# Attention value products of each half's two narrowest steps, made in one run from one ring slot

## The chip, the cores and the metric

The kernel runs on one core of one Trainium2 chip. The metric is the device time of one execution in microseconds (us). The kernel before takes 613.49 us (median of 3 runs, 612.75 to 614.45). The engines are TensorE (PE, with its weight loads listed as PEld), VectorE (DVE), ScalarE (ACT), GpSimd (POOL) and SyncE (SP, which issues the DMAs).

## The reference, cut to what matters

One transformer block with adaptive layer norm: causal attention, then a mixture of experts. Only the attention is touched.

```
B, S, H = 2, 1024, 256 ; 16 heads of 16
scores = einsum("bnqd,bnkd->bnqk", q, k) * scale
scores = where(causal, -inf, scores)
attn   = softmax(scores)
out    = einsum("bnqk,bnkd->bnqd", attn, v)
x      = x + ga * (out @ W_out.T + b_out)
# then: layer norm, gate (top 4 of 16 experts), 16 experts, shared expert
```

## The kernel before

**Repetitions.** Attention is done in NIT = 8 repetitions n = 0 to 7, each for four heads (HG) of one batch. A repetition has two halves of 512 queries (qc), and walks over NS = 12 steps s. A step is one tile of 128 keys against the queries of its half that may see it. Steps 0 to 3 are the first half, with 512, 384, 256 and 128 query columns. Steps 4 to 11 are the second half: five of 512 columns, then 384 (step 9), 256 (step 10) and 128 (step 11). The steps on the diagonal are 0 to 3 and 8 to 11.

**A step's way through the engines.** PE makes the scores S(s) of four heads into one of three PSUM banks, in one to four pieces (`scores`, L2303). ACT takes the exponential into the ring of chances `Pr` (L1491). On a diagonal step POOL then zeroes the part above the diagonal in two instructions, each behind a small `tick` (L1292, L1294). PE then makes the value products P(s) into one PSUM bank `pvb`: four matmuls, each over a quarter of the array's columns, side by side (`products`, L2287; float32, so that the trace lists 8 for one step). The ring has two slots, so ACT's exponential of step s waits until P(s-2) is done (L1489). After the last step of a half ACT copies `pvb` out (`evict`, L1423), PE transposes the copy (`turn_out`, L2272), and DVE takes a reciprocal and a product from that (L1740, L1743).

**The other work between them.** The row maxima that the softmax of repetition n+1 needs are found while repetition n runs. They come in 38 units U0 to U37 (`score_unit`, L2182 for the causal mask and L2185 for the products), each into one of three banks, which DVE reduces (L1609). A unit has to wait until the unit three before it has been reduced: `m_red`, in `score_unit`. The order matters in two places. After U10 DVE has the maxima of the first half, and rounds them into parts in four instructions (L1717, L1719, L1722, L1724); after U37 it does the same for the second half, with one more (L1709). All these instructions, the reductions and L1740 and L1743 stand in one order in DVE's queue. The parts are transposed on PE (L2157), copied by DVE (L1731) and sent by SP into the rows of `Qs` (L796). The scores of a half wait for that DMA (`aug_in`). The last repetition, n = 7, has no units.

**The order on PE.** It is a list, `ORDER`, made from costs per column; P(s-1) follows the last piece of S(s):

```
        if first + n == HG:
            order.append(("products", s - 1))
```

Two stretches of it matter here.

- *Site A*, in the first half: S(3), U10, **P(2)**, turn_out (not at n = 0), S(4,0), U11, S(4,1), U12, S(4,2), U13, S(4,3), U14, **P(3)**, S(5,0), U15, and so on.
- *Site B*, where one repetition ends and the next begins: S(11), U37, **P(10)**, then of the next repetition S(0,0), U0, U1, S(0,1), U2, S(0,2), U3, S(0,3), U4, **P(11)**, S(1,0), and so on. There are seven such borders.

Late work of the attention's end is put between: from n = 4 on transposes, projections and router steps (`LATE_PE`, `LATE_ACT`, `LATE_POOL`), in site A of n = 4 and 5 transposes of the attention's output (L2318) that need a PSUM bank which ACT and DVE read (L1427, L1743).

Of the kernel before, what the change touches and what calls it, by code (L numbers as in the profile page):

```python
# [15 lines left out]
P = 128  # L16
# [5 lines left out]
CH = 512  # L22
NC = T // CH
TPC = CH // P
HG = 4
# [50 lines left out]
SLOTS = 3  # L76
# [35 lines left out]
def packed(widths):  # L112
# [4 lines left out]
        groups += [(i, j, n) for j in range(0, HG, n)]  # L117
    return groups


UNIT_GROUPS = packed([w for _, _, _, w in ROWS])
HEAD_GROUPS = packed([step_width(_s) for _s in range(NS)])
# [248 lines left out]
def program(nc, x, wqk, bqk, wv, bv, wout, bout, cT, wmod, wgate, wsh, wexp, qkd, modrows, hTd, xd, padd, zd, wd, out):  # L371
    with ExitStack() as ctx:
# [458 lines left out]
        def _(sp):  # L831
# [56 lines left out]
            def load_turned(c):  # L888
                if c < 2:
                    sp.wait_ge(e_ps, (NIT - 1) * HEADS)  # L890
                    sp.wait_ge(pv_done, (NIT - 1) * NS)
                else:
                    sp.wait_ge(s_ps, FC * (c - 1))
                sp.wait_ge(hT_out[c], 32)
                sp.dma_start(SX[c % 2][:, :, :], hTd[c].rearrange("p (k n) -> p k n", k=KH)).then_inc(sx_in[c % 2], 16)
# [31 lines left out]
            def load_words(k):  # L927

                if k == 0:

                    sp.wait_ge(staged_v[LAST_SLOT], 16 * (1 + (NIT - 1) // SLOTS))
                if k in (3, 6):
                    sp.wait_ge(e_ps, (5 + k // 3) * HEADS)
                    sp.wait_ge(pv_done, (5 + k // 3) * NS)
                place_free(k)
                raw, words = (Wshraw[k], wsh[:, k * SHALF:(k + 1) * SHALF]) if k < NSH else (Wraw[PLACE[k]], wexp[k - NSH])
                sp.dma_start(raw[:, :], words).then_inc(w_raw[k], 16)
# [24 lines left out]
            def body(n, at, first, last):  # L962
# [50 lines left out]
                if n + SLOTS - 1 < NIT:  # L1013

                    sp.wait_ge(e_ps, n * HEADS + 1)
                    sp.wait_ge(pv_done, n * NS + 1)
                    stage(n + (SLOTS - 1), (slot + SLOTS - 1) % SLOTS)
                    stage_values(n + (SLOTS - 1), (slot + SLOTS - 1) % SLOTS)
                if not last:
# [87 lines left out]
        def _(pool):  # L1107
# [174 lines left out]
            def body(n, at, first, last):  # L1282
                if n == -1:
                    return
                for s in range(NS):
                    if on_diagonal(s):
                        for pair in range(HG // 2):
                            k = masked_before(s) + pair

                            pool.wait_ge(exp_done, n * (EXP * HEADS) + EXP * (group_of(HEAD_GROUPS, s, 2 * pair + 1) + 1))  # L1290

                            nc.gpsimd.tensor_tensor(tick[:, k:k + 1], ident[:, 0:1], ident[:, 0:1], ALU.mult)  # L1292
                            v = Pr[(2 * s + pair) % 4][:, :, 0:P]
                            nc.gpsimd.affine_select(out=v, in_=v, compare_op=ALU.is_ge, fill=0.0, base=0,  # L1294
                                                    pattern=[[0, 2], [1, P]], channel_multiplier=-1).then_inc(masked, 1)
                    for piece in LATE_POOL.get((n, s), ()):
                        work(piece)
                    for k in PRE_POOL.get((n, s), ()):
                        split_item(k)
# [23 lines left out]
        def _(act):  # L1323
# [93 lines left out]

            def evict(o, qc):

                act.wait_ge(pv_done, (o - qc) * (NS // 2) + (TPC if qc == 0 else NS))  # L1420
                if o >= 2:
                    act.wait_ge(oT_ps, o - 1)
                nc.scalar.activation(OT[qc][:, :], pvb, ACT.Copy).then_inc(ot_ready, 1)  # L1423
# [30 lines left out]
            def rows_high(c):  # L1454

                act.wait_ge(sx_in[c % 2], 16 * (c // 2 + 1))
                if c == 1:
                    act.wait_ge(pv_done, NIT * NS)
                if c >= 2:
                    act.wait_ge(s_ps, FC * (c - 1))  # L1460
                nc.scalar.activation(XH[c % 2][:, :, :], SX[c % 2][:, :, :], ACT.Copy).then_inc(sx_high, 1)
# [16 lines left out]
            def body(n, at, first, last):  # L1478
# [6 lines left out]
                for p, (s, j, heads) in enumerate(HEAD_GROUPS):  # L1485
                    w = step_width(s)
                    act.wait_ge(e_ps, n * HEADS + (p + 1))
                    if j == 0 and not (n == 0 and s < 2):
                        act.wait_ge(pv_done, n * NS + (s - 1))  # L1489
                    first = HG * (s % 2) + j  # L1490
                    nc.scalar.activation(Prall[:, first:first + heads, 0:w],  # L1491
                                         ebank[(n * HEADS + p) % RING][:, 0:heads * w].rearrange("p (j w) -> p j w", w=w),
                                         ACT.Exp, scale=SCALE).then_inc(exp_done, EXP)
                    if j <= 1 < j + heads:
                        for piece in LATE_ACT.get((n, s), ()):
                            work(piece)
                    if j + heads == HG:
                        if s == 0 and n:
                            evict(n * 2 - 1, 1)
                        if s == TPC:  # L1500
                            evict(n * 2, 0)
# [3 lines left out]
            def s_gates(c, f):  # L1505
                i, n = FC * c + f, FEATS[f]
                act.wait_ge(s_ps, i + 1)
                if i >= 2:
                    act.wait_ge(s_mult, i - 1)
                else:  # L1510
                    act.wait_ge(pv_done, NIT * NS)
                nc.scalar.activation(s_gate[i % 2][0:n, :], s_up[i % 2][0][0:n, :], ACT.Silu).then_inc(s_silu, 1)

            def s_round(c, f):
# [623 lines left out]
        def _(pe):  # L2138
# [133 lines left out]
                    ins = nc.tensor.transpose(tb[:, t * P:(t + 1) * P], OT[o % 2][:, t * P:(t + 1) * P], ident[:, :])  # L2272
                ins.then_inc(oT_ps, 1)

            def products(n, slot, s):

                qc, kt = STEPS[s]
                q0 = max(0, kt - TPC * qc) * P
                w = CH - q0
                if on_diagonal(s):  # L2280
                    pe.wait_ge(masked, n * NMASK + masked_before(s + 1))
                else:
                    pe.wait_ge(exp_done, n * (EXP * HEADS) + EXP * (group_of(HEAD_GROUPS, s, HG - 1) + 1))
                if kt == 0 and (n or qc):
                    pe.wait_ge(ot_ready, n * 2 + qc)
                for j in range(HG):
                    ins = nc.tensor.matmul(pvb[32 * j:32 * j + 32, q0:CH], Vst[slot][:, kt, 32 * j:32 * j + 32],  # L2287
                                           Pr[(2 * s + j // 2) % 4][:, j % 2, 0:w],
                                           start=(kt == 0), stop=(kt == TPC * (qc + 1) - 1), skip_group_check=True)
                ins.then_inc(pv_done, 1)  # L2290

            def scores(n, slot, turn, p):
# [113 lines left out]
            def body(n, at, first, last):  # L2406
# [9 lines left out]
                for what, i in ORDER:  # L2416
# [4 lines left out]
                    if what == "products":  # L2421
# [3 lines left out]
                            turn_max_waits(n, 1)  # L2425
                        if i == 5 and not last:
                            turn_max_waits(n + 1, 0)
                        if i >= 0:
                            products(n, slot, i)
                        elif n:  # L2430
                            products(n - 1, at(-1)[0], NS - 1)
                    if what == "max" and (i == 1 or not last):
                        turn_max()
                    if what == "out" and (not last if i == 0 else n):
# [4 lines left out]
                        for piece in LATE_PE.get((n, i), ()):  # L2439
                            work(piece)  # L2440
            attention(body)
            products(NIT - 1, (NIT - 1) % SLOTS, NS - 1)
            pe.wait_ge(exp_done, NIT * EXP * HEADS)

            def s_multiply(c, f):
# [224 lines left out]
```

## Time and profile before

| what | value |
|---|---|
| time, median of 3 runs | 613.49 us (612.75 to 614.45) |
| time of the profiled execution | 611.76 us |
| its span, first to last instruction | 610.0 us |
| attention, first to last value product | 79.5 to 353.5 us |
| PE busy | 563.1 us (92%) |
| DVE busy | 464.7 us (76%) |
| ACT busy | 365.5 us (60%) |
| POOL busy | 341.4 us (56%) |
| value products, L2287 | 82.5 us, x768 |
| mean granted clock of PE | 0.981 |

Busy PE time is modelled, as matmuls are pipelined. How long PE really takes for a piece of work is read from the starts of it and of what follows. A note in brackets behind a row of a timeline says how long the engine was idle before it, and what ended that.

### The profile page before, as it was taken

The numbers are of one execution on the slowest core, as the hardware profiler recorded it, in microseconds if no ns is written. First come the engines' busy times: TensorE is split into PE (matmuls) and PEld (weight loads), VectorE is DVE, ScalarE is ACT, GpSimd is POOL, SyncE is SP. The second block draws the span as 40 slices with busy tenths as digits, with TensorE's granted clock in tenths as the row PEclk, the third lists the DMA queues.
The fourth block names the chain that finished last, engine by engine and source line by source line (L and its number), as shares of the span: only waits on it lengthen the run. The fifth ranks groups of instructions, "written<-read, shape, count | busy, mean of one in ns | idle before, by whom it ended". The sixth has DMA issues, their size and how long they took to land. (4 is left out here: it accounts for less than half of the span.)

```text
span 610.0 us, 13427 instructions
## 1 busy us (share of the span) xinstructions
PE 563.1 (92%) x3923; PEld 384.9 (63%) x3923; DVE 464.7 (76%) x1324; ACT 365.5 (60%) x797; POOL 341.4 (56%) x646
## 2 busy tenths in 40 slices
PE   8998999899999899899987898899999999999975
PEld 7896634334343444444343376787899999999971
DVE  5858988878888768778948459898976676767647
ACT  4765576667666556545857663464566666666650
POOL 5005662646567455855648786784256555565550
PEclk9979999999999999999999979999999999999997
DMA  8479579884638281852215143667994444444886
GB/s 292 112 189 252 154 176 219 217 192 98 159 89 239 96 212 63 180 189 77 84 53 183 65 157 116 219 215 215 400 382 129 141 131 137 133 134 143 324 294 212
DMA packets 65887, 107.92 MB, mean 177 GB/s; under 512 B 13705, under 2 KB 52377, under 8 KB 64026
## 3 DMA queue, kind: packets, MB, share of 16 engines
q1 hardware_dynamic: 58954, 87.93, 49.5%
q0 software_dynamic: 6864, 19.15, 8.1%
q8 instruction: 34, 0.56, 0.4%
q14 instruction: 35, 0.29, 0.2%
HBM read 60.90 MB, written 43.88 MB: 172 GB/s over the span
## 5 line engine op out<-in xcount | busy, mean ns | idle before, releaser
L1491 ACT ACTIVATE Pr<-bank 128x512 f32<-128x512 f32 (+1 forms) x304 | 157.8, 580 | 96.4 <-PE bank L2303 92.5
L1609 DVE TENSOR_REDUCE mxA<-bank 128x1 f32<-128x384 f32 (+3 forms) x176 | 104.3, 633 | 25.8 <-PE bank L2185 25.7
L1315 POOL DMA_INDIRECT expert_rows<-Y,YIX x79 | 77.9, 986 | 72.0 <-ACT Y L1556 67.3
L2303 PE MATMUL bank<-Qs,Ks 99*128 99x512 bf16 (+3 forms) x384 | 111.0, 330 | 5.5 <-DMA Qs<-MT 2.6
L2185 PE MATMUL bank<-Ks,Qs 96*128 96x512 bf16 (+3 forms) x384 | 110.2, 326 | 2.4 <-DVE mxB L1609 1.9
L1609 DVE TENSOR_REDUCE mxB<-bank 128x1 f32<-128x512 f32 x128 | 81.9, 680 | 12.8 <-PE bank L2185 12.8
L2287 PE MATMUL bank<-Pr,Vst 128*32 128x512 f32 (+3 forms) x768 | 82.5, 502 | 6.0 <-POOL Pr L1294 4.9
L1292 POOL TENSOR_TENSOR tick<-ident 128x1 f32<-128x1 f32 x128 | 25.6, 200 | 98.2 <-ACT Pr L1491 98.0
L1244 POOL DMA_INDIRECT chosen_rows<-Hx,pos x64 | 67.5, 1055 | 19.9 <-issue 18.4
L2555 PE MATMUL bank<-W,xh 128*128 x316 | 78.0, 328 | 0.7 <-issue 0.7
L2303 PEld LDWEIGHTS bank<-Qs,Ks 99*128 99x128 bf16 x384 | 34.0, 98 | 52.7 <-ACT Pr L1491 31.2
L2089 DVE TENSOR_TENSOR act_a<-bank,sg 128x176 f32<-128x176 f32 x79 | 26.9, 341 | 41.3 <-ACT sg L1540 31.7
L2185 PEld LDWEIGHTS bank<-Ks,Qs 96*128 96x128 bf16 x384 | 36.1, 98 | 30.8 <-DVE mxB L1609 6.8
L1294 POOL TENSOR_SCALAR_AFFINE_SELECT Pr<-Pr 128x256 f32<-128x256 f32 x128 | 53.3, 416 | 0.0
L2555 PEld LDWEIGHTS bank<-W,xh 128*128 128x128 f32 x316 | 52.0, 188 | 1.8 <-issue 1.3
L2555 PE MATMUL bank<-W,xl 128*128 x158 | 51.1, 323 | 0.0
L1540 ACT ACTIVATE sg<-bank 128x176 f32<-128x176 f32 x79 | 25.1, 318 | 41.1 <-PE bank L2555 41.1
L2182 PE MATMUL bank<-mask,identb 128*128 128x128 bf16 (+2 forms) x176 | 43.3, 246 | 4.8 <-DVE mxA L1609 2.3
L1556 ACT ACTIVATE Y<-bank,IW 128x256 f32<-128x256 f32 x79 | 37.6, 476 | 14.0 <-PE bank L2584 12.1
L2287 PEld LDWEIGHTS bank<-Pr,Vst 128*32 128x32 f32 x768 | 15.3, 108 | 32.6 <-issue 18.3
L2459 PE MATMUL bank<-XH,W 128*128 128x512 f32 (+1 forms) x96 | 32.5, 405 | 3.2 <-DVE s_act L2027 3.2
L2097 DVE TENSOR_TENSOR al<-bank,ah 128x256 fp32r<-128x256 f32 x79 | 32.7, 415 | 1.0 <-ACT ah L1546 1.0
(256 smaller groups left out, 1271.6 us busy)
## 6 DMA issues: line engine op xcount, KB each, us to landing
G<-chosen_rows SPq DMA_DIRECT2D x79, 134.0 KB
W<-expert_words SPq DMA_DIRECT2D x7, 1088.0 KB, 8.2
qk_parts<-AP SPq DMA_DIRECT2D x32, 192.0 KB, 3.0
Z<-expert_rows SPq DMA_DIRECT2D x12, 512.0 KB, 5.7
Wraw<-in_wexp SPq DMA_DIRECT2D x9, 608.0 KB, 5.4
SA<-in_wexp SPq DMA_DIRECT2D x7, 608.0 KB, 4.5
Vst<-Vall SPq DMA_DIRECT2D x8, 512.0 KB
expert_words<-SH SPq DMA_DIRECT2D x7, 480.0 KB, 3.9
```

Of the source, the lines that this page charges most:

```text
L1244: nc.gpsimd.indirect_dma_start(out=xd, out_offset=bass.IndirectOffsetOnAxis(ap=pos[:, c * TPC + t, j:j + 1], axis=0), in_=chosen(c)[:, t, ...
L1294: nc.gpsimd.affine_select(out=v, in_=v, compare_op=ALU.is_ge, fill=0.0, base=0, pattern=[[0, 2], [1, P]], channel_multiplier=-1).then_inc( ...
L1315: nc.gpsimd.indirect_dma_start(out=zd, out_offset=bass.IndirectOffsetOnAxis(ap=YIX[:, b:b + 1], axis=0), in_=Y[b % YRING], in_offset=None) ...
L1491: nc.scalar.activation(Prall[:, first:first + heads, 0:w], ebank[(n * HEADS + p) % RING][:, 0:heads * w].rearrange("p (j w) -> p j w", w=w ...
L1556: nc.scalar.activation(Y[u % YRING], ybank[:, 0:H], ACT.Identity, scale=IW[:, u % IWRING, 1:2]).then_inc(y_read, 1)
L1609: nc.vector.tensor_reduce(dst, mbank[(n * UNITS + u) % RING][:, 0:heads * w].rearrange("p (j w) -> p j w", w=w), AX.X, ALU.max).then_inc(m ...
L2097: nc.vector.tensor_tensor(al[u % 2][:, :], abank[:, 0:2 * P], ah[u % 2][:, :].bitcast(F32), ALU.subtract).then_inc(al_done, 1)
L2182: nc.tensor.matmul(bank[:, :, w - P:w], identb[:, :], mask[:, :].unsqueeze(1).broadcast_to([P, heads, P]), start=True, stop=False, skip_gr ...
L2185: ins = nc.tensor.matmul(bank[:, j, :], Qs[slot][0:NPR, i // TPC, first + j, (i % TPC) * P:(i % TPC + 1) * P], Ks[slot][0:NPR, first + j, ...
L2287: ins = nc.tensor.matmul(pvb[32 * j:32 * j + 32, q0:CH], Vst[slot][:, kt, 32 * j:32 * j + 32], Pr[(2 * s + j // 2) % 4][:, j % 2, 0:w], st ...
L2303: ins = nc.tensor.matmul(ebank[(n * HEADS + p) % RING][:, j * w:(j + 1) * w], Ks[slot][0:NAUG, first + j, kt * P:(kt + 1) * P], Qs[slot][0 ...
L2555: ins = nc.tensor.matmul(ubank[u % 2][:, 0:2 * EI], x_part[u % 2][:, k * P:(k + 1) * P], words(u, first + k * 2 * EI, 2 * EI), start=(k == ...
```

## The change

The chances of a step of 128 columns are put behind those of the step before it, in the same ring slot: 256 and 128 columns fit into 512. So steps 2 and 3 share a slot, and steps 10 and 11. The ring is counted in groups of steps (`V_GROUPS`: ten of them), and products are made group by group. P(2) and P(3) are issued together at the place where P(3) was, and P(10) and P(11) together where P(11) was. `pv_done` counts ten for a repetition in place of twelve; ACT's exponential waits only at a group's first step, for the group before the last. `ORDER` is the same list.

```diff
+V_GROUPS = value_groups()      # [0] [1] [2,3] [4] [5] [6] [7] [8] [9] [10,11]
+NV = len(V_GROUPS)
+V_OF = {s: g for g, steps in enumerate(V_GROUPS) for s in steps}
+V_AT = {s: sum(step_width(t) for t in steps if t < s) for steps in V_GROUPS for s in steps}
+V_HALF = V_OF[TPC]
...
-                            v = Pr[(2 * s + pair) % 4][:, :, 0:P]
+                            v = Pr[(2 * V_OF[s] + pair) % 4][:, :, V_AT[s]:V_AT[s] + P]
...
-                act.wait_ge(pv_done, (o - qc) * (NS // 2) + (TPC if qc == 0 else NS))
+                act.wait_ge(pv_done, (o - qc) // 2 * NV + (V_HALF if qc == 0 else NV))
...
-                    if j == 0 and not (n == 0 and s < 2):
-                        act.wait_ge(pv_done, n * NS + (s - 1))
-                    first = HG * (s % 2) + j
-                    nc.scalar.activation(Prall[:, first:first + heads, 0:w],
+                    g = V_OF[s]
+                    if j == 0 and s == V_GROUPS[g][0] and not (n == 0 and g < 2):
+                        act.wait_ge(pv_done, n * NV + (g - 1))
+                    first = HG * (g % 2) + j
+                    nc.scalar.activation(Prall[:, first:first + heads, V_AT[s]:V_AT[s] + w],
...
-            def products(n, slot, s):
+            def products(n, slot, g):
+                for s in V_GROUPS[g]:
...
+                    for j in range(HG):
+                        ins = nc.tensor.matmul(pvb[32 * j:32 * j + 32, q0:CH], Vst[slot][:, kt, 32 * j:32 * j + 32],
+                                               Pr[(2 * g + j // 2) % 4][:, j % 2, V_AT[s]:V_AT[s] + w],
+                                               start=(kt == 0), stop=(kt == TPC * (qc + 1) - 1), skip_group_check=True)
                 ins.then_inc(pv_done, 1)
...
-                        if i >= 0:
-                            products(n, slot, i)
-                        elif n:
-                            products(n - 1, at(-1)[0], NS - 1)
+                        if i >= 0 and i == V_GROUPS[V_OF[i]][-1]:
+                            products(n, slot, V_OF[i])
+                        if i < 0 and n:
+                            products(n - 1, at(-1)[0], NV - 1)
```

Elsewhere NS becomes NV in the waits on `pv_done`: SP's three (L891, L934, L1016) and ACT's two at the end of attention.

## Rows read from the trace of the kernel before

**Rows 1.** Windows, n = 2 to 3: us, then busy us (count) of each engine, PEclk, DMA share, GB/s.
```profile
145.00:180.00 35.00, 33.78 (x254) 14.08 (x250) 29.41 (x63) 22.94 (x45) 21.92 (x64) 1.00 0.51 132
```
**Rows 2.** Waits, whole span: us in total, times, longest us.
```profile
ACT Pr L1491 <- PE bank L2303: 92.5, 92, 4.2
...
PE bank L2287 <- POOL Pr L1294: 4.9, 3, 3.0
...
PE bank L2303 <- DMA Qs<-MT: 2.6, 3, 1.2
...
PE bank L2182 <- DVE mxA L1609: 2.3, 5, 0.6
```
**Rows 3.** Timeline of PE, site A of n = 2: start us, us, instruction, [idle before].
```profile
145.44 0.38 PE L2185 MATMUL bank<-Ks,Qs 96*128 96x512 bf16 x1
145.75 0.64 PE L2287 MATMUL bank<-Pr,Vst 128*32 128x256 f32 x8
146.32 0.66 PE L2272 MATMUL bank<-ident,OT 128*128 128x128 f32 x4
...
147.03 0.38 PE L2185 MATMUL bank<-Ks,Qs 96*128 96x512 bf16 x1
147.25 0.38 PE L2303 MATMUL bank<-Qs,Ks 99*128 99x512 bf16 x1
...
148.90 0.39 PE L2185 MATMUL bank<-Ks,Qs 96*128 96x512 bf16 x1 [0.39 <-DVE mxB L1609]
149.22 0.43 PE L2287 MATMUL bank<-Pr,Vst 128*32 128x128 f32 x8
149.57 0.39 PE L2303 MATMUL bank<-Qs,Ks 99*128 99x512 bf16 x1
```
**Rows 4.** Timeline of DVE, the same site.
```profile
145.86 0.69 DVE L1609 TENSOR_REDUCE mxA<-bank 128x1 f32<-128x512 f32 x1 [0.60 <-PE bank L2185]
...
147.44 0.17 DVE L1724 TENSOR_TENSOR MP<-mr,MP 128x16 bf16<-128x16 f32 x1
147.53 0.25 DVE L1740 RECIPROCAL R<-bank 128x16 f32<-128x16 f32 x1
...
148.16 2.47 DVE L1609 TENSOR_REDUCE mxB<-bank 128x1 f32<-128x512 f32 x4
...
153.29 0.69 DVE L1609 TENSOR_REDUCE mxB<-bank 128x1 f32<-128x512 f32 x1 [0.27 <-PE bank L2185]
```
**Rows 5.** Timeline of PE, site B between n = 2 and 3.
```profile
170.25 0.23 PE L2182 MATMUL bank<-mask,identb 128*128 128x128 bf16 x1 [0.44 <-DVE mxA L1609]
...
171.17 0.43 PE L2287 MATMUL bank<-Pr,Vst 128*32 128x128 f32 x8
```
**Rows 6.** Timeline of DVE, the same border.
```profile
167.41 0.69 DVE L1609 TENSOR_REDUCE mxA<-bank 128x1 f32<-128x512 f32 x1 [0.60 <-PE bank L2185]
...
169.51 4.33 DVE L1609 TENSOR_REDUCE mxA<-bank 128x4 f32<-128x512 f32 x8
```
**Rows 7.** Timeline of PE, site A of n = 4.
```profile
209.12 0.63 PE L2272 MATMUL bank<-ident,OT 128*128 128x128 f32 x4 [0.47 <-ACT AT L1427]
210.56 0.66 PE L2318 MATMUL bank<-ident,AP 128*128 128x128 f32 x4 [0.81 <-DVE AP L1743]
```
**Rows 8.** Timeline of PE, border of n = 5 and 6, and U17 of n = 6.
```profile
275.86 1.93 PE L2352 MATMUL bank<-Wg,hv 128*128 128x16 f32 x16 [0.58 <-ACT hv L1434]
...
291.79 0.39 PE L2185 MATMUL bank<-Ks,Qs 96*128 96x512 bf16 x1 [0.29 <-DVE mxB L1609]
```
**Rows 9.** Timeline of PE, n = 7 after S(4).
```profile
324.75 0.39 PE L2303 MATMUL bank<-Qs,Ks 99*128 99x512 bf16 x1 [0.31 <-ACT Pr L1491]
...
326.17 0.20 PE L2363 MATMUL bank<-SEL,tri 128*128 128x64 f16 x1 [0.67 <-DVE SEL L1809]
```
**Rows 10.** Windows around two waits of PE, columns as in rows 1.
```profile
115.00:118.00 3.00, 1.79 (x10) 0.74 (x9) 2.20 (x8) 1.04 (x3) 2.59 (x5) 1.00 0.38 86
...
351.40:354.00 2.60, 1.80 (x17) 0.54 (x18) 2.53 (x7) 0.02 (x1) 2.42 (x5) 0.50 0.00 0
```

More of the change, by code:

```diff
@@ L118, in packed, with value_groups @@
     return groups
+def value_groups():
+    groups = []
+    for s in range(NS):
+        if step_width(s) == P:
+            groups[-1].append(s)
+        else:
+            groups.append([s])
+    return groups
+V_GROUPS = value_groups()
[3 more added lines that the diff above has]
+V_HALF = V_OF[TPC]
+assert NV % 2 == 0
 UNIT_GROUPS = packed([w for _, _, _, w in ROWS])
@@ L890, in load_turned @@
                     sp.wait_ge(e_ps, (NIT - 1) * HEADS)
-                    sp.wait_ge(pv_done, (NIT - 1) * NS)
+                    sp.wait_ge(pv_done, (NIT - 1) * NV)
                 else:
@@ L933, in load_words @@
                     sp.wait_ge(e_ps, (5 + k // 3) * HEADS)
-                    sp.wait_ge(pv_done, (5 + k // 3) * NS)
+                    sp.wait_ge(pv_done, (5 + k // 3) * NV)
                 place_free(k)
@@ L1015, in body @@
                     sp.wait_ge(e_ps, n * HEADS + 1)
-                    sp.wait_ge(pv_done, n * NS + 1)
+                    sp.wait_ge(pv_done, n * NV + 1)
                     stage(n + (SLOTS - 1), (slot + SLOTS - 1) % SLOTS)
@@ L1457, in rows_high @@
                 if c == 1:
-                    act.wait_ge(pv_done, NIT * NS)
+                    act.wait_ge(pv_done, NIT * NV)
                 if c >= 2:
@@ L1510, in s_gates @@
                 else:
[L1511 removed]
+                    act.wait_ge(pv_done, NIT * NV)
                 nc.scalar.activation(s_gate[i % 2][0:n, :], s_up[i % 2][0][0:n, :], ACT.Silu).then_inc(s_silu, 1)
@@ L2273, in turn_out @@
                 ins.then_inc(oT_ps, 1)
-            def products(n, slot, s):
[L2277 to L2289, printed above, removed]
+            def products(n, slot, g):
+                for s in V_GROUPS[g]:
+                    qc, kt = STEPS[s]
+                    q0 = max(0, kt - TPC * qc) * P
+                    w = CH - q0
+                    if on_diagonal(s):
+                        pe.wait_ge(masked, n * NMASK + masked_before(s + 1))
+                    else:
+                        pe.wait_ge(exp_done, n * (EXP * HEADS) + EXP * (group_of(HEAD_GROUPS, s, HG - 1) + 1))
+                    if kt == 0 and (n or qc):
+                        pe.wait_ge(ot_ready, n * 2 + qc)
+                    for j in range(HG):
+                        ins = nc.tensor.matmul(pvb[32 * j:32 * j + 32, q0:CH], Vst[slot][:, kt, 32 * j:32 * j + 32],
+                                               Pr[(2 * g + j // 2) % 4][:, j % 2, V_AT[s]:V_AT[s] + w],
+                                               start=(kt == 0), stop=(kt == TPC * (qc + 1) - 1), skip_group_check=True)
                 ins.then_inc(pv_done, 1)
@@ L2441, in _ @@
             attention(body)
-            products(NIT - 1, (NIT - 1) % SLOTS, NS - 1)
+            products(NIT - 1, (NIT - 1) % SLOTS, NV - 1)
             pe.wait_ge(exp_done, NIT * EXP * HEADS)
```

## The prediction

> **What bounds the kernel now.** I read the windows over the attention first. In a plain stretch PE is busy for 33.78 of 35.00 us and DVE for 29.41, at a granted clock of 1.00 [rows 1]: PE sets the pace there, and DVE is close enough behind to hold it in places. So the next view is the waits, for what PE waits on [rows 2]: five times on a reduction of `mxA` before L2182, three times on the `Qs<-MT` DMA, three times on a mask of POOL. ACT, by contrast, waits 92 times on PE's scores, 92.5 us in all; the `pv_done` waits that the change loosens are not what holds it. Last come the timelines of PE and DVE over the two places where a product moves, repetition by repetition. There the reader is to see one thing: what PE waits for between the old place of the 256-column product and its new one, and where that wait's chain begins.
>
> **A run of products, priced.** At site A P(2) takes from 145.75 to 146.32, 0.57 us until the next start; P(3) takes from 149.22 to 149.57, 0.35 [rows 3]. 128 columns more are thus 0.22 us, and 0.35 - 0.22 = 0.13 is a run's fixed part. On the way in, P(2) starts 0.31 after U10 began, where a unit is otherwise followed after 0.22 (147.03 to 147.25): 0.09 more [rows 3]. So a run that goes away saves up to 0.22, and P(2) joined to P(3) lengthens that run by 0.57 - 0.13 = 0.44 at the least, 0.57 at the most (if the two steps do not overlap at all). Each pass of the four matmuls has a small change-over that I do not split off; I take 0.46, near the lower end, because the weights of the second step can be loaded during the first as they are within a step. If PE never waited, 16 merged runs (two in each of 8 repetitions) would bring 16 x (0.57 + 0.09 - 0.46) = 16 x 0.20 = 3.2 us.
>
> **Site A, n = 2 and 3.** After P(2) come the transposes, three pieces of S(4) with U11 to U13, a fourth piece, and then U14, which starts only at 148.90 after an idle 0.39 [rows 3]. It needs U11's bank, and DVE reduces U11 first in the four from 148.16 on, 2.47 / 4 = 0.62 each: 148.78 [rows 4]. Why so late? DVE's chain starts with U10's reduction at 145.86, for which DVE had been idle 0.60, waiting for PE. Behind it stand the rounding of the maxima, the reciprocal and the product, up to 148.16; the reciprocal at 147.53 follows the rounding's last instruction at 147.44 with no idle time noted, so DVE is not held up by PE's transposes there. So U14 hangs on U10, which stands *before* P(2) and is not moved. Taking P(2) out between them brings PE to U14 earlier by 0.57 + 0.09 = 0.66, and U14 still starts at 148.90: the wait grows by 0.66. P(2) was work done in the shadow of that chain. Its 0.46 now stands behind U14, where PE is the pace-setter: DVE is idle again, waiting for PE, at 153.29 [rows 4], and no wait of PE stands between U14 and the next border that could swallow it. So +0.46 at n = 2, and the same pattern at n = 3 (U14 at 179.80).
>
> **Site B, the borders up to 4 to 5.** The same shape: DVE reduces U37 at 167.41, after 0.60 idle; rounds; and starts on U0 only at 169.51, in a block of eight of 0.54 each [rows 6]. U3 needs U0's bank, and PE waits 0.44 for it at 170.25 [rows 5]. P(10) lies between U37 and U3, in the shadow; in the new kernel it joins P(11) at 171.17, behind it. +0.46. The waits view counts five such waits on `mxA` [rows 2]: borders 0-1, 1-2, 2-3, 3-4 and 4-5.
>
> **Site A, other repetitions.** At n = 0 and 1 PE waits behind P(2) for the DMA that brings the maxima's parts, before S(4): two of the three such waits, 2.6 in all and the longest 1.2 [rows 2]; the third is at n = 6. That DMA hangs on a transpose that comes before S(2), so it too does not come earlier: +0.46 each, but at n = 1 traffic in the queues may hold the landing where it is and take back what site A and the border before it cost. Bounds for that 0 to -0.9; I take -0.1, as the same three DMAs are issued only after DVE's copy, which moves along. At n = 4 and 5 the transposes behind P(2) wait 0.47 for a copy of ACT, then L2318 waits 0.81 for DVE's product [rows 7]; both chains start before or beside P(2): +0.46 each.
>
> **n = 6 and 7.** At border 5-6 P(10) is followed by the router's logits, which wait 0.58 for ACT [rows 8], so P(10) is covered there too; behind it DVE, with the router's steps between its reductions, has some slack. Bounds 0 and 0.46; I take 0.3. At site A of n = 6 U17 waits 0.29 for DVE just behind P(3) (idle as modelled; from start to start it is more) [rows 8]: PE's delay is taken out of that wait, 0. At border 6-7 and in n = 7 there are no units; S(0) and S(4) go at ACT's pace, one piece for each exponential. P(2) of n = 7 gives up one of the three waits on POOL's masks, but the last piece of S(4) waits 0.31 for ACT at 324.75 and the step behind P(3) for DVE at 326.17, 0.67 idle [rows 9]: neither gain nor loss. The last two products end attention behind POOL's masks, the longest wait of the three, 3.0 [rows 2], in either order: 0.
>
> **Edits at nothing.** POOL's masks and ACT's exponentials keep their sizes and only write at another column. The exponentials of steps 3 and 11 lose a wait, and those of 4 and 0 get an older one; ACT waits for scores anyway. No wait is added on SP or POOL, and what their thresholds on `pv_done` stand for is the same product as before (the first of a repetition, or all of it). `evict` still follows the last product of its half, 0.46 later with PE.
>
> **The sum.** Site A n = 0 to 5: 6 x 0.46 = 2.8. Borders 0-1 to 4-5: 5 x 0.46 = 2.3. Border 5-6: 0.3. n = 1: -0.1. Together +5.3 us. The stages behind attention are started by PE and shift with it. The profiled execution took 611.76 (span 610.0 and 1.76 around it), so 617.1 for it; the runs' median lies 1.73 above the profiled one, so I predict **618.8**.
>
> **Rivals.**
> *The switches decide.* If the waits at U14, U3 and behind the DMA do not grow, only the saved fixed parts are left, 3.2 us: 610.3, faster. The place is DVE's queue at site A: the reciprocal and product behind the rounding need PE's transposes, which come 0.66 earlier now. If DVE in truth waited there for PE, U11's reduction and with it U14 would move up. It decides from the point where DVE is idle before the reciprocal; the timeline shows none, and site B has no such instruction at all. Chance 0.06.
> *The loss is given back.* Each later wait of PE on something that does not move with PE (the DMA at n = 1, ACT and DVE with late work at n = 4 to 6) takes some out. If n = 4 to 6 and n = 1 lose nothing, what is left is sites A of n = 0, 2, 3 and borders 1-2 to 3-4: 6 x 0.46 = 2.8, less up to half again of that in DVE's busy stretches: 1.4, 614.9. For it: late waits are there. Against it: DVE is idle for PE again within 5 us of U14. Chance 0.10.
> *The clock falls.* The wait of 1.2 before S(4) of n = 1 stands [rows 2] in a window at 1.00, while after the 3.0 us wait at the end of n = 7 the window shows 0.50, the lower of its two levels, 1.2 GHz [rows 10]. The new waits are about 0.4 + 0.7 = 1.1, and at n = 4 and 5 two follow each other (1.1 and 0.8 within 2 us). Should the clock fall there, a stretch like that of 351.40, 2.60 us at half speed, costs 1.3; at two places 2.6: 621.4. Chance 0.06.
> The Trainium skill, page "TensorE: Matmul & The Clock Gate", section "HAM oscillation", speaks against the change here: idle gaps between bursts of matmuls let the clock be gated, so that the next burst starts slow. The window with the 1.2 wait does not bear that out for waits of this length; the one behind 3.0 us does.
>
> **How the numbers follow.** My forecast has 0.78. Its own range: with 0.44 a site, no loss at border 5-6 and -0.9 at n = 1, 11 x 0.44 - 0.9 = +3.9, 617.4; with 0.57 at 12 places +6.8, 620.3; the runs themselves lie 0.7 below to 1.0 above their median. The range reaches down to cover most of the second rival and up towards the third: 615.6 to 621.0. A measurement can tell 0.3% from no change, 1.84 us. Faster: 0.06, the first rival. Within: 0.10, the second. Slower: 0.84.
>
> **What would show it.** PE's wait before U14 at n = 2 and 3 grown from 0.39 to about 1.05, before U3 at the borders from 0.44 to about 1.1, before S(4) at n = 1 from 1.2 to about 1.9; U10 to U14 and U37 to U3 as far apart as now; joined runs of about 0.81 us from start to the next; a repetition longer by 0.9. It is wrong if U14 or U3 comes earlier after U10 or U37 than now, if the joined run is much shorter, or if PE's other waits in a repetition shrink by what these grow.

## The result, and the profile after

| what | before | after |
|---|---|---|
| time, median | 613.12 us (610.56 to 614.45, 4 runs) | 624.54 us (618.91 to 628.56, 4 runs) |
| ratio to before, 95% interval | | 1.0152 [1.0101, 1.0203] |
| time of the profiled execution | 611.76 us | 625.74 us |
| its span | 610.0 us | 624.0 us |
| mean granted clock of PE | 0.981 | 0.967 |

The change makes the kernel slower. Ratios, here and below, leave out an execution more than 1.5% above its kernel's fastest (here 628.56). A second series, with 6 runs of the changed kernel, gave 1.0234 [1.0185, 1.0283]. The forecast, 618.8 us, had the direction and missed the size: the median lies above the range's upper end of 621.0. The profiled executions differ by 14.0 us, where the sum had 5.3.

**The cover, as it was forecast.** PE at site A of n = 2 in the kernel after (start us, us, instruction, idle before); it answers to [rows 3]:

```profile
149.10 0.38 PE L2204 MATMUL bank<-Ks,Qs 96*128 96x512 bf16 x1
149.32 0.60 PE L2291 MATMUL bank<-ident,OT 128*128 128x128 f32 x4
150.27 0.39 PE L2323 MATMUL bank<-Qs,Ks 99*128 99x512 bf16 x1 [0.35 <-DMA Qs<-MT]
...
152.56 0.39 PE L2204 MATMUL bank<-Ks,Qs 96*128 96x512 bf16 x1 [0.58 <-DVE mxB L1628]
152.88 0.86 PE L2307 MATMUL bank<-Pr,Vst 128*32 128x256 f32 x16
153.67 0.39 PE L2323 MATMUL bank<-Qs,Ks 99*128 99x512 bf16 x1
```

The reader is to compare two distances. U10 to U14 is 152.56 - 149.10 = 3.46 us, and before it was 148.90 - 145.44 = 3.46 [rows 3]: taking P(2) out from between moved U14 by nothing. PE now idles 0.35 + 0.58 = 0.93 there, in two waits, in place of 0.39. And the joined run behind U14 takes 153.67 - 152.88 = 0.79, where P(3) alone took 0.35 [rows 3]: 0.44 longer.

The border between n = 2 and 3 has the same shape, with the wait before U3 at 1.11 where it was 0.44 [rows 5]. U37 to U3 is 174.35 - 171.09 = 3.26 us. U37 of the kernel before, then the rows after:

```profile
167.00 0.38 PE L2185 MATMUL bank<-Ks,Qs 96*128 96x512 bf16 x1
```

```profile
171.09 0.38 PE L2204 MATMUL bank<-Ks,Qs 96*128 96x512 bf16 x1
...
174.35 0.23 PE L2201 MATMUL bank<-mask,identb 128*128 128x128 bf16 x1 [1.11 <-DVE mxA L1628]
...
175.27 0.86 PE L2307 MATMUL bank<-Pr,Vst 128*32 128x256 f32 x16
176.06 0.34 PE L2323 MATMUL bank<-Qs,Ks 99*128 99x384 bf16 x1
```

Before it was 170.25 - 167.00 = 3.25, with 170.25 from [rows 5].

DVE at site A of n = 2 in the kernel after says why U14 stayed: U10's reduction still waits for PE's scores and starts 0.42 after U10 as before [rows 4], and U11's block follows 2.30 behind it as before.

```profile
149.52 0.69 DVE L1628 TENSOR_REDUCE mxA<-bank 128x1 f32<-128x512 f32 x1 [0.60 <-PE bank L2204]
...
151.82 2.48 DVE L1628 TENSOR_REDUCE mxB<-bank 128x1 f32<-128x512 f32 x4
```

**What came on top: the clock.** Windows of the kernel after (us, busy us and count of PE, PEld, DVE, ACT, POOL, then PEclk, DMA share, GB/s). First the plain stretch of [rows 1], then four stretches inside the attention, then the attention up to 344:

```profile
145.00:180.00 35.00, 32.95 (x252) 14.03 (x252) 28.58 (x58) 22.77 (x47) 19.83 (x51) 1.00 0.43 112
...
118.40:121.80 3.40, 3.40 (x22) 1.07 (x20) 2.60 (x4) 2.02 (x4) 3.40 (x4) 0.50 0.94 346
254.90:258.40 3.50, 3.50 (x11) 1.55 (x11) 1.50 (x3) 1.93 (x4) 3.25 (x5) 0.51 1.10 219
285.70:292.50 6.80, 6.80 (x37) 4.01 (x40) 3.48 (x7) 2.39 (x4) 1.17 (x5) 0.50 0.09 35
326.60:333.40 6.80, 6.24 (x32) 1.57 (x32) 1.68 (x8) 4.44 (x11) 5.46 (x14) 0.50 0.12 43
75.00:344.00 269.00, 242.55 (x1742) 107.05 (x1741) 205.82 (x469) 164.90 (x321) 151.07 (x381) 0.96 0.53 143
```

Four times PE falls to 0.50, the lower of its two levels (1.2 GHz of 2.4), for 20.5 us in all, while it is busy all the time or nearly. The profile of the kernel before has none from 75 to 330 us:

```profile
75.00:330.00 255.00, 237.26 (x1747) 103.00 (x1746) 203.93 (x470) 164.76 (x321) 151.02 (x381) 1.00 0.56 150
```

What PE did before the falls is in its timeline. Before the first three there is a wait, and the clock falls within 0.2 to 1.3 us of its end. The fourth, at 326.6, begins inside a wait, for which the profile names no cause.

```profile
117.67 0.39 PE L2323 MATMUL bank<-Qs,Ks 99*128 99x512 bf16 x1 [1.70 <-DMA Qs<-MT]
...
253.27 0.63 PE L2291 MATMUL bank<-ident,OT 128*128 128x128 f32 x4 [1.05 <-ACT AT L1445]
254.73 0.96 PE L2338 MATMUL bank<-ident,AP 128*128 128x128 f32 x4 [0.83 <-DVE AP L1762]
...
284.40 2.43 PE L2372 MATMUL bank<-Wg,hv 128*128 128x16 f32 x16 [1.16 <-ACT hv L1452]
...
327.13 0.59 PE L2323 MATMUL bank<-Qs,Ks 99*128 99x512 bf16 x1 [0.83 <-issue]
```

At each of these places a product used to fill part of a wait, which was shorter then: 1.21 before S(4) of n = 1 (the 1.2 of [rows 2]), 0.47 for the same copy of ACT at n = 4 [rows 7] and at n = 5, 0.58 before the router's logits [rows 8], and 0.26 where P(10) of n = 6 stood. Only the 0.83 for DVE's product was as long before (0.84).

**Where the 14.0 us lie.** A repetition is measured on PE from the transpose of the second half's maxima (L2157, L2176 after) to the next one; "falls" are stretches at half clock in it.

| n | before, us | after, us | difference | falls in it, after |
|---|---|---|---|---|
| 0 | 30.82 | 32.42 | +1.60 | |
| 1 | 31.77 | 33.95 | +2.18 | 118.4 to 121.8 |
| 2 | 30.91 | 31.78 | +0.87 | |
| 3 | 30.87 | 31.75 | +0.88 | |
| 4 | 37.69 | 38.73 | +1.04 | |
| 5 | 40.43 | 46.20 | +5.77 | 254.9 to 258.4, 285.7 to 292.5 |
| 6 | 36.60 | 38.50 | +1.90 | 326.6 to 333.4 |
| 7, to the last product | 33.89 | 33.07 | -0.82 | (before: 333.7 to 337.1) |
| up to n = 0, and behind the attention | | | -0.12, +0.73 | |

Where no fall lies (n = 2 and 3) a repetition is longer by 0.87, two sites of 0.435. Taken through the list of the sum, that is 5 x 0.87 for n = 0 to 4 and some 0.9 + 0.1 for n = 5 and 6 (0.90 and 0.14 in the deep-filled kernel below, which has no falls there): 5.35, against 5.3 forecast. What remains, 8.7, lies where falls are, but for 0.7 at n = 0 and 0.7 behind the attention.

### The profile page after: what moved, and what is told of

Read it like the earlier page. It is cut to its first block and busy times, and to the rows that moved or that the text cites. A ratio compares the mean times of both kernels' runs of the same rounds, so it can differ in the third digit from the quotient of the medians.

```text
span 624.0 us, 13427 instructions
## 1 busy us (share of the span) xinstructions
PE 568.1 (91%) x3923; PEld 388.4 (62%) x3923; DVE 467.6 (75%) x1324; ACT 365.5 (59%) x797; POOL 340.2 (55%) x646
## 5 line engine op out<-in xcount | busy, mean ns | idle before, releaser
L1628 DVE TENSOR_REDUCE mxA<-bank 128x1 f32<-128x384 f32 (+3 forms) x176 | 105.3, 636 | 33.3 <-PE bank L2204 33.2
L2323 PE MATMUL bank<-Qs,Ks 99*128 99x512 bf16 (+3 forms) x384 | 113.7, 338 | 9.8 <-DMA Qs<-MT 6.8
L2204 PE MATMUL bank<-Ks,Qs 96*128 96x512 bf16 (+3 forms) x384 | 112.8, 334 | 2.7 <-DVE mxB L1628 2.1
L2307 PEld LDWEIGHTS bank<-Pr,Vst 128*32 128x32 f32 x768 | 17.4, 112 | 32.3 <-issue 20.2
```

What stands on the lines that cost most here:

```text
L1628: nc.vector.tensor_reduce(dst, mbank[(n * UNITS + u) % RING][:, 0:heads * w].rearrange("p (j w) -> p j w", w=w), AX.X, ALU.max).then_inc(m ...
L2204: ins = nc.tensor.matmul(bank[:, j, :], Qs[slot][0:NPR, i // TPC, first + j, (i % TPC) * P:(i % TPC + 1) * P], Ks[slot][0:NPR, first + j, ...
L2323: ins = nc.tensor.matmul(ebank[(n * HEADS + p) % RING][:, j * w:(j + 1) * w], Ks[slot][0:NAUG, first + j, kt * P:(kt + 1) * P], Qs[slot][0 ...
```

## The experiments

Ratios are to runs of the kernel before on the same chip. "At half clock" is 2 x (1 - mean clock) x span, the median over a kernel's runs; the kernel before has 24.9 us of it over 84 runs, and in its profile most of it lies outside the attention.

**The two halves and the slots, apart.** One kernel is the changed one again. Three more keep the new slots but issue the products of some groups step by step, at their old places:

```diff
-                        if i >= 0 and i == V_GROUPS[V_OF[i]][-1]:
+                        if i >= 0 and V_OF[i] in SPLIT:
+                            products(n, slot, V_OF[i], [i])
+                        elif i >= 0 and i == V_GROUPS[V_OF[i]][-1]:
                             products(n, slot, V_OF[i])
```

SPLIT holds the second half's group (only P(2) and P(3) are joined), the first half's (only P(10) and P(11)), or both (slots only). `pv_done` still counts groups.

> The changed kernel once more, to see what of its time is fixed. Cover theory alone (a joined run is 0.46 us longer and stands behind a wait that did not move, 11 places and a bit): 613.1 + 5.3 = 618.4 in every run, within 0.3%. Cover and clock (the longer waits also let TensorE's clock fall to its lower level for some us, not at the same places in every run): runs spread from about 618 to 629, median 621 to 626; the trace shows stretches at half clock inside attention, each costing up to half its length (1.7 us of 3.4, 3.4 of 6.8), and the repetitions without one are 0.87 us longer than before, as in the first profile.

> Shared slots, but only P(2) and P(3) are made in one run; P(10) stays at its old place. Cover: 6 x 0.46 = +2.8, 615.9. Cover and clock: the same, and a fall behind the waits for the DMA (n = 0, 1) or behind the transposes (n = 4, 5) in some runs, 1 to 2 us each: 616 to 619. If the shared slots were the cost: +11, as the whole change.

> Shared slots, but only P(10) and P(11) are made in one run; P(2) stays at its old place. Cover: 5 x 0.46 + 0.3 = +2.6, 615.7. Cover and clock: the same, and a fall at the border of n = 5 and 6, where PE now waits some 1.2 us for the router's rows, or of 6 and 7, 2 to 4 us: 616 to 620. U3 waits 1.1 in place of 0.44 at five borders.

> The shared slots, the loosened waits and the count of ten alone: P(2) and P(10) are issued at their old places. Cover, with or without clock: as before, 613.1, within 0.3%. Rival, that the layout or the loosened waits of ACT cost something (exponentials written at another column, masks read there): slower by up to the whole +11.

| kernel | median us | ratio | repetitions 2 and 3, us | at half clock |
|---|---|---|---|---|
| before (17 runs) | 610.30 | | 30.91, 30.87 | 24.9 (84 runs) |
| changed, again | 625.87 | 1.0234 [1.0185, 1.0283] | 31.78, 31.75 | 44.2 |
| first half joined | 617.25 | 1.0103 [1.0056, 1.0151] | 31.35, 31.31 | 33.3 |
| second half joined | 616.56 | 1.0100 [1.0055, 1.0145] | 31.35, 31.32 | 24.6 |
| slots only | 610.95 | 0.9994 [0.9965, 1.0024] | 30.92, 30.88 | 23.8 |

The slots and the looser `pv_done` cost nothing. Each joined half costs 0.44 in a clean repetition, and the two add up to the 0.87. Over the whole kernel the halves also add up within their intervals (1.03% + 1.00% beside 2.34%), but each costs more than its cover, about 2.7 us or 0.4%. For the first half the half-clock time is up by 8 us. For the second it is not; its profiled run, 612.62, is the lowest of its six and shows no fall before 332.7, so where its other runs lost some 4 us more is not shown.

The changed kernel's two profiles have one program and other falls. In the second one n = 1 has none, and n = 0 has one. Windows of the second:

```profile
83.30:86.70 3.40, 3.40 (x22) 1.04 (x20) 2.23 (x4) 1.91 (x5) 3.33 (x9) 0.50 0.81 189
112.00:146.00 34.00, 31.94 (x247) 13.88 (x245) 27.72 (x56) 21.94 (x43) 19.67 (x50) 1.00 0.52 134
...
213.00:216.40 3.40, 3.40 (x12) 1.11 (x14) 2.22 (x4) 2.68 (x5) 2.44 (x6) 0.50 1.06 297
```

Here n = 0 takes 34.52 (32.42 in the first profile) and n = 1 takes 31.75 (33.95). So one fall of 3.4 us goes with 2.1 to 2.2 us more in its repetition. Less the difference in the wait for the DMA ahead of it (at n = 0 2.75 us against 2.23, at n = 1 0.75 against 1.70) it is 1.6 and 1.3.

**The joined run ahead of the wait.** If only the place is wrong, the run should go before U14 and U3, into the wait. The other kernel does that to the kernel before, whose P(3) and P(11) also stand behind the wait:

```diff
+    for _unit, _step in ((14, 3), (3, -1)):
+        ORDER.remove(("products", _step))
+        ORDER.insert(ORDER.index(("unit", _unit)), ("products", _step))
```

> The changed kernel with both joined runs moved into the cover: P(2) with P(3) before U14, P(10) with P(11) before U3, in place of behind U14 and U4. Cover: PE reaches U14 0.66 us early, spends 0.79 on the run, and still waits; U14 and U3 start as in the kernel before, and P(3) and P(11) too are now hidden: 0.45 us saved against the kernel before at 11 places, -4.9, 608. The waits are no longer than in the kernel before, so no falls of the clock beyond those of before. Rival, that the joined run itself is dear (a change-over between the two steps): no gain, 613 or more.

> The kernel before with P(3) issued before U14 and P(11) before U3; nothing joined. Cover: P(3) and P(11) are hidden by waits of 0.56 and 0.60 from start to start: 0.35 to 0.45 saved at 11 places, -3.9 to -4.9, 608 to 609, as e5 within 0.3%: joining itself is worth nothing where PE waits anyway. If the saved switches count, e5 is ahead of this by up to 3 us.

Measured: 618.01 against 611.42, 1.0091 [1.0056, 1.0126], with the joined run early; 611.39, 0.9976 [0.9944, 1.0009], for the kernel before with its products early. Both expectations missed. In clean repetitions joined early is 30.78 and 30.74, the other 30.76 and 30.73: the place is indeed the whole 0.87, but only 0.13 is gained beyond that. PE at site A of n = 2, joined early:

```profile
149.25 0.86 PE L2310 MATMUL bank<-Pr,Vst 128*32 128x256 f32 x16
150.04 0.39 PE L2207 MATMUL bank<-Ks,Qs 96*128 96x512 bf16 x1
...
152.30 0.39 PE L2207 MATMUL bank<-Ks,Qs 96*128 96x512 bf16 x1
152.62 1.06 PE L2310 MATMUL bank<-Pr,Vst 128*32 128x512 f32 x8
```

and DVE beside it:

```profile
149.17 2.47 DVE L1631 TENSOR_REDUCE mxB<-bank 128x1 f32<-128x512 f32 x4
151.56 0.68 DVE L1631 TENSOR_REDUCE mxA<-bank 128x4 f32<-128x512 f32 x1
152.16 1.88 DVE L1631 TENSOR_REDUCE mxB<-bank 128x1 f32<-128x512 f32 x3
154.26 0.69 DVE L1631 TENSOR_REDUCE mxB<-bank 128x1 f32<-128x512 f32 x1 [0.23 <-PE bank L2207]
```

DVE reduces without a gap from 149.17 to 154.0. A product saved behind U14 brings PE sooner to units whose banks DVE has not yet reduced. DVE was the next limit, 0.13 us behind.

At n = 0, 1, 4 and 5 the new place is no cover at all. There the waits that P(2) stood in come before S(4) (for the DMA, or for ACT's copy and DVE's product), and U14 follows without a wait, in the profile of before as well. So the run in front of U14 stands behind those waits, and they stay as long as in the changed kernel (1.05 and 0.81 at n = 4). S(4), the run and U14 at n = 1, joined early:

```profile
117.17 0.39 PE L2326 MATMUL bank<-Qs,Ks 99*128 99x512 bf16 x1 [1.21 <-DMA Qs<-MT]
...
118.79 0.86 PE L2310 MATMUL bank<-Pr,Vst 128*32 128x256 f32 x16
119.58 0.39 PE L2207 MATMUL bank<-Ks,Qs 96*128 96x512 bf16 x1
```

and S(4) and U14 in the other kernel:

```profile
116.47 0.39 PE L2306 MATMUL bank<-Qs,Ks 99*128 99x512 bf16 x1 [0.48 <-DMA Qs<-MT]
...
118.46 0.39 PE L2188 MATMUL bank<-Ks,Qs 96*128 96x512 bf16 x1
```

From S(4) to U14 it is 2.41 us against 1.99: P(2) is paid in full. And the joined early kernel still has falls in its trace (211.0 to 217.8, begun in the wait of 0.81 at n = 4, and 282.7 to 286.1). Its n = 4 and 5 take 41.17 and 43.15, 6.0 us more together than the other kernel's 37.59 and 40.72, which is nearly all of its loss.

**The waits filled.** If the longer waits cost cover alone, useless matmuls in them cost nothing and gain nothing. If the clock matters, they gain. In the first kernel three 512-column matmuls of a unit's shape go where P(2) and P(10) were, into the bank that the next unit overwrites; the second kernel puts two into the kernel before, behind P(2) and P(10); the third (deep) puts up to ten into the changed kernel's longer waits, 10, 8, 3, 3, 6, 6, 6 of them at P(2) of n = 0 to 6 and 3, 3, 3, 3, 3, 6, 4 at P(10). The first kernel's edit:

```diff
+            def fill(n, slot, u, k):
+                pe.wait_ge(m_red, n * UNITS + (u - RING + 1))
+                for _ in range(k):
+                    nc.tensor.matmul(mbank[(n * UNITS + u) % RING][:, 0:CH], Qs[slot][0:NPR, 0, 0, 0:P], Ks[slot][0:NPR, 0, 0:CH],
+                                     start=True, stop=True)
...
+                    if what == "products" and i == 2 and not last:
+                        fill(n + 1, nxt, DIAG_UNITS, 3)
+                    if what == "products" and i == 10 and not last:
+                        fill(n + 1, nxt, UNITS, 3)
```

> The changed kernel with three useless products of 512 columns (0.65 us, into the bank that the next unit will overwrite) at the old places of P(2) and P(10), in n = 0 to 6. Cover: they cost nothing, as P(2) and P(10) cost nothing there. Clock: PE's waits are as short as in the kernel before again, so the clock does not fall more often, and the time comes down to what cover alone gives, 613.1 + 5.3 = 618.4, with a spread like that of before. If the clock has no part, the time stays as the changed kernel's, about 624.

> The kernel before with two useless products of 512 columns (0.44 us) added behind P(2) and behind P(10) in n = 0 to 6. Cover: hidden by the waits at U14, at U3, for the DMA and for ACT's copies, 0 to +0.5 in sum: 613 to 614. If PE's own work were the bound at these places: 14 x 0.44 = +6.2, 619.

> The changed kernel with useless products of 512 columns (0.22 us each, into the bank that the next unit will overwrite) at the old places of P(2) and P(10), as many as PE's wait there is long: at P(2) 10, 8, 3, 3, 6, 6, 6 of them for n = 0 to 6, at P(10) 3, and 6 and 4 at the last two borders. Cover: 5.35 us above the kernel before (0.87 for each of five repetitions, 0.9 for n = 5 to 6, 0.1 for 6 to 7), 1.0087 of it. Clock: no stretch at half clock in attention before some 330 us, where the kernel before has its first, so the same 1.0087, closer than the filled one of the last job (1.0108), whose trace had two falls left. If falls do not come from PE's waits: falls stay, 1.01 to 1.02.

| kernel | median us | ratio | at half clock |
|---|---|---|---|
| changed, 3 in each wait | 618.47 | 1.0108 [1.0066, 1.0149] | 25.8 |
| before, 2 in each wait | 612.91 | 1.0016 [0.9993, 1.0038] | 23.2 |
| changed, deep | 615.16 | 1.0074 [1.0045, 1.0103] | 19.6 |

The deep filling, with 67 useless matmuls more on PE, takes the change from 1.0234 to 1.0074; the cover alone would be 5.35 / 610.5, or 1.0088, inside that interval. Windows of the deep one, over the attention:

```profile
75.00:330.00 255.00, 242.84 (x1771) 109.22 (x1768) 199.12 (x452) 159.64 (x312) 146.28 (x375) 1.00 0.53 143
```

Its repetitions 2 and 3 take 31.79 and 31.76, as in the changed kernel. PE at site A of n = 2, deep-filled, shows that the wait's end has not moved: 151.12 - 147.66 = 3.46 once more, with three fills of about 0.21 in it.

```profile
147.66 0.38 PE L2204 MATMUL bank<-Ks,Qs 96*128 96x512 bf16 x1
147.88 0.81 PE L2332 MATMUL bank<-Ks,Qs 96*128 96x512 bf16 x3
...
151.12 0.39 PE L2204 MATMUL bank<-Ks,Qs 96*128 96x512 bf16 x1 [0.47 <-DVE mxB L1628]
```

So the deep filling leaves the cover's loss and takes away the rest. With three in each wait two falls are left in the trace ahead of 330 us (86.0 and 283.9). In the kernel before, whose profile has no fall from 75 to 330 us to take away, filling gains nothing.

**The long waits alone, the short ones alone.** Joined runs only where a wait becomes long (P(2) at n = 0, 1, 4, 5 and P(10) at n = 5, 6), and only at all other places, by a set of (n, group) that is issued step by step:

```diff
+                        if i >= 0 and (n, V_OF[i]) in APART:
+                            products(n, slot, V_OF[i], [i])
```

> Joined only where PE's wait becomes longest: P(2) of n = 0, 1, 4 and 5, P(10) of n = 5 and 6; all others at their old places. Cover: 4 x 0.435 + 0.45 = 2.2 us, 1.0036. Cover and clock: the falls of the changed kernel stay (behind the DMA at n = 0 or 1, behind the transposes at n = 4 or 5, at the border of 5 and 6): 2.2 + 3 to 8 us, 1.008 to 1.017.

> The other half: joined at P(2) of n = 2, 3, 6 and 7 and at P(10) of n = 0 to 4 and 7, where PE's wait becomes 0.75 (before U14) or 1.28 (before U3) and no fall was seen. Cover: 2 x 0.435 + 5 x 0.435 = 3.05 us, 1.0050. Cover and clock: the same 1.0050, no falls before 330 us; clearly less than e11, though cover alone has it above e11.

Measured: 618.38, 1.0095 [1.0058, 1.0132], and 614.19, 1.0047 [1.0015, 1.0080]. Cover alone would be 1.0036 for the long ones; they cost more. For the short ones the ratio is what cover alone gives, 1.0050. But the trace of the short ones has two falls ahead of 330 us, where none was expected. Window and PE row of the first, at 240.4:

```profile
215.00:250.00 35.00, 32.08 (x224) 14.58 (x222) 25.70 (x56) 18.84 (x37) 17.55 (x49) 0.95 0.46 119
...
239.55 0.23 PE L2202 MATMUL bank<-mask,identb 128*128 128x128 bf16 x1 [1.46 <-DVE mxA L1629]
```

It follows 0.8 us behind U3 of the border of n = 4 and 5, where this kernel joins P(10) to P(11): the wait there, 1.46 against 0.55 before, had become a long one too. The second, at 281.3, comes 2.7 us behind a wait of 0.62 before the logits, with P(10) in its place.

**Joined early, and filled.** This was to leave neither loss. First three fills in each place, then the deep counts.

> The joined runs moved before U14 and U3, as in e5, with three useless products (0.65 us) at the old places of P(2) and P(10). Clock: e5 was 1.0091 of before because its trace has two falls (211 to 218 and 283 to 286 us) and repetitions without one are 0.13 shorter than before; with the waits filled the falls go and it comes to about -0.13 x 7 = -0.9 us, 0.9985, as e6. Rival, that the joined run is dear when it stands before U14: it stays at 1.005 or more.

> e10 (joined runs before U14 and U3) with as many useless products as in e9 in place of three. Clock: no falls before 330 us, repetitions of 30.8, about -0.13 x 7 = -0.9 us: 0.998 to 1.002. Rival, that the joined run in the cover is dear: 1.005 or more without a fall in its trace.

Measured: 617.84, 1.0096 [1.0058, 1.0133], with 31.4 us at half clock, and 613.27, 1.0071 [1.0047, 1.0094], with 21.4. Both missed. In the first, one fall lies in the attention ahead of 330 us, at the border of n = 5 and 6, after a wait of 0.51 before the logits, which is no longer than that of the kernel before [rows 8]:

```profile
250.00:285.00 35.00, 33.06 (x231) 16.86 (x224) 24.38 (x55) 18.77 (x38) 19.36 (x43) 0.95 0.48 140
```

So a fall does not need a lengthened wait. The second has none in the attention before 353.6, yet n = 0, 1 and 5 are longer than in the kernel before with its products early by 1.3, 0.8 and 0.9 (32.41, 31.75, 41.61 against 31.10, 30.93, 40.72). As in the joined early kernel, the run in front of U14 is not covered there: from S(4) to U14 it takes 2.41 or 2.42 us at n = 0, 1, 4 and 5, against 1.98 or 1.99: four times the 0.43 of the joined run, 1.7 us. At n = 0 PE still waits 0.50 for the DMA behind its ten fills, and S(4) starts 0.8 later after the transpose of the maxima (5.38 us against 4.59); at n = 1 the eight fills overran the wait by 0.3. That is 2.8 of its 3.5 us, read from one trace; the rest is not shown.

**Less work, and slower.** The strongest test leaves work out: P(2) and P(10) of n = 0 to 6 are not computed, so the joined run is P(3) or P(11) alone and there is no cover to lose. The longer waits remain. The second kernel adds the deep fills to it.

```diff
-                for s in V_GROUPS[g]:
+                for s in V_GROUPS[g] if n == NIT - 1 else V_GROUPS[g][-1:]:
```

> The changed kernel, with the products P(2) and P(10) of n = 0 to 6 left out altogether (their part of the attention's sum is missing); P(3) and P(11) stay at their places. Cover: they cost nothing at their old places, so without them, and with nothing put behind the waits, it is as fast as the kernel before: 1.000, clean repetitions of 30.9 us. Cover and clock: less work, but PE's waits are as long as in the changed kernel, so the clock falls as often as there: slower than before, by 3 to 8 us, 1.005 to 1.013, though the clean repetitions are 30.9.

> f1 (same products left out), with the waits filled by useless products as in e9. Clock: no falls before some 330 us, as the kernel before: 0.998 to 1.002. If f1 is slower for another reason than the clock: it stays where f1 is.

Measured: 620.94 against 609.81, **1.0201 [1.0169, 1.0233]**, with 48.3 us at half clock; filled, 612.87, 1.0064 [1.0041, 1.0087], with 23.2. With 14 runs of products less than the kernel before, the kernel is slower by 2%. Windows of it:

```profile
75.00:330.00 255.00, 231.41 (x1588) 102.08 (x1587) 198.25 (x448) 156.96 (x308) 145.09 (x373) 0.96 0.53 142
250.00:285.00 35.00, 32.04 (x199) 17.18 (x199) 23.91 (x51) 17.74 (x34) 20.16 (x40) 0.92 0.56 159
```

The loss is more than the 3 to 8 us that was expected. Among its six runs the time goes with the half-clock time at 0.42 us for each us (r = 0.94); 0.5 is the most that a halved clock can cost. 23 us more of it are then, as an estimate, some 10 of the 11 us. The filled one has the half-clock time of the kernel before again, and 8 of the 11 us are gone. It should have come down to 1.000 and did not, and its trace has a fall from 312.3 to 322.5, where none was expected; its profiled run, 608.43, is its lowest, and what its others lose is not shown.

**Fills at the end of the attention, for the kernel before.** In the profile of the kernel before the clock itself falls at 350.8, in the 3.0 us wait on POOL [rows 2], 0.6 us ahead of its end at 351.38. Its products go early as above, and twelve useless matmuls go before P(10) of n = 7.

> e6 (the kernel before, P(3) before U14 and P(11) before U3) with twelve useless products (2.6 us) before P(10) of n = 7, where PE waits 3.0 us for POOL's masks and the clock falls behind it (350.8 to 357.6 in the trace of before). Clock: no fall there, 1 to 3 us less than e6: 0.993 to 0.997. If falls do not come from the wait: as e6, 0.998.

Measured: 608.78, 0.9979 [0.9946, 1.0012], with 15.8 us at half clock. The fall at 350.8 is gone, and the trace has another at 316.4 to 323.2. Half-clock time is down by 9 us, and no gain is shown. No kernel tried here is clearly faster than the one before.

## Why the prediction was right in direction and wrong in size

- **The price of a run.** 0.46 us for what P(2) adds to P(3): 0.79 - 0.35 = 0.44 in the trace, 0.435 from repetitions.
- **Site A and the borders.** U14 and U3 did not come earlier (3.46 and 3.46; U37 to U3 3.25 before and 3.26 after). The wait before U3 grew from 0.44 to 1.11, as forecast; before U14 it became 0.58, with a new one of 0.35 for the DMA ahead of S(4): 0.93 where about 1.05 was forecast. The sum of cover, 5.3, came out at some 5.35: 0.87 at n = 2 and 3, 0.87, 0.90 and 0.14 at n = 4, 5 and 6 of the deep-filled kernel, and the same 0.87 taken for n = 0 and 1. First half, second half and slots alone (0.44, 0.44 and 0 in a repetition) show it by themselves.
- **The switches decide.** Fallen: U10 to U14 stays at 3.46 with P(2) gone from between, and with useless matmuls in its place, so DVE was not waiting for PE's transposes.
- **The loss is given back.** Fallen for n = 4 to 6, and for n = 1 as well. The second profile has 31.75 there, no longer than the 31.77 in the profile of before, but only since that run's DMA landed late: in the profiles of slots only, before filled and before with its products early n = 1 takes 30.87 to 30.93, and 31.75 is again some 0.87 above that. The 1.21 that the sum took for the kernel's was that run's.
- **The failed step: the clock falls.** The prediction gave it 0.06, at n = 4 and 5 only, with two stretches of 2.6 us at half speed, 1.3 us each. The price of a short fall was near (1.3 to 1.6); the chance, the number and the length were not. It let the one window with a 1.2 us wait at a granted 1.00 stand for all waits of that length, and it priced the new waits at about 1.1, though the same forecast has 1.9 before S(4) of n = 1. The runs show that such a wait is followed by a fall in some executions and not in others. In the profile after, the 1.70 at n = 1 is followed by one and the 2.23 at n = 0 is not; 1.05 and 0.83 at n = 5 are, and 1.05 and 0.81 at the same place of n = 4 are not. In the second profile 2.75 at n = 0 is. Inside the attention the profile after has 20.5 us of falls, some of 6.8 us, and n = 5 alone lost 4.9. The term that the forecast took as 0 was 6 to 10 us (11.4 and 15.6 between the medians of the two series, less 5.35).
- **What brings the falls.** That the longer waits bring most of the added falls is shown by the kernel with work left out, by the filled ones and by a count over all 18 profiles. At n = 4 and 5, where the first of the two waits has become 1.05, a fall begins in the second or within 2 us of it in 6 of 12 cases; where the first is 0.48 or less, in none of 24. Behind the logits' wait one begins within some 3 us in 5 of 6 cases at 1.16, and in 3 of 12 at 0.62 or less. Before U3 a wait of 1.11 was followed by none in 20, one of 1.45 by one in 2 of 5. Why one wait is followed by a fall and the next is not stays open, and so does a loss of 3 to 4 us in the kernel with the second half joined and in the one with work left out and filled, where the half-clock time is no higher than before.
- Not forecast: at n = 0 the third DMA of the maxima lands 4.90 us after the transpose in place of 4.16. In the twelve profiles in which P(2) had gone from its place or useless matmuls stood beside it, it was 4.72 to 5.45, and in the six with P(2) in place and nothing beside it 4.13 to 4.61. The cause stays open.

The Trainium skill, page "TensorE: Matmul & The Clock Gate", section "A second HAM failure mode: psum-queue depth-cycling", says that many short idles between groups of matmuls can make the clock go back and forth, and that the throughput suffers while the median matmul looks right. The trace agrees on the second: outside the falls a unit of 512 columns takes 0.38 in both kernels [rows 3], and the attention still loses its time in 20.5 us at 0.50. That it is the number of short idles that counts, no run here shows.

## What to carry to other kernels

Before an instruction is taken out from in front of a wait, ask whose chain ends that wait: if the chain starts earlier, the work there was free, and behind the wait it is paid in full (0.435 of 0.46 us here). Ask it at each repetition: a place in front of U14 was cover at n = 2 and 3, and none at n = 0, 1, 4 and 5, where the wait came earlier. On PE price also the idle time itself: waits that grow from about half a microsecond to one or two can bring the half clock over the busy stretch that follows, which cost more here (6 to 10 us) than the work moved (5.35). Where waits can't be shortened, compare the granted clock window by window, and over several runs, since one profile shows one draw of it.

## What the runs showed of the hardware

- Leaving 14 runs of products out of PE's queue made the kernel 2% slower; putting 67 useless matmuls into the changed one made it 1.6% faster (1.0234 to 1.0074).
- In these traces the falls inside the attention last from 3.4 to 10.2 us. The same program has them at other places in its next execution.
- Between runs of one kernel the time goes with the half-clock time: 0.27 us per us in the kernel before (84 runs, r = 0.72), and 0.30 to 0.45 in the eight variants in which r is above 0.8.
